# A VectorE wait for the first four message gathers, ahead of the third group of count one-hots

### What does this kernel compute?

```python
def _L0_gnn_ref(x, W_rel, b_rel, W_self, b_self, edge_src, edge_dst, edge_type, node_type):
    xr = jnp.einsum('nd,rde->rne', x, W_rel)
    msg = xr[edge_type, edge_src] + b_rel[edge_type]
    agg = jax.ops.segment_sum(msg, edge_dst, num_segments=N_NODES)
    xs = jnp.einsum('nd,tde->tne', x, W_self)
    h_self = xs[node_type, jnp.arange(N_NODES)] + b_self[node_type]
    return jax.nn.relu(h_self + agg)
...
def _L1_gnn_ref(x, edge_index, W_l, W_r, b, ln_g, ln_b):
    cnt = jax.ops.segment_sum(jnp.ones((src.shape[0],), x.dtype), tgt, num_segments=n)
    inv_cnt = (1.0 / jnp.maximum(cnt, 1.0))[:, None]
    for i in range(W_l.shape[0]):
        agg = jax.ops.segment_sum(x[src], tgt, num_segments=n) * inv_cnt
        ...
```

### What does the change do?

VectorE waits, behind the low parts of weight 3 and ahead of the third group of count one-hots, until two semaphores stand at 32. Each of them is counted up by 16 by each of two gathers, so that the first four gathers have landed then.

```diff
             for g in range(NCF):
                 if g == 2:
                     w_lows(3)
+                    v.wait_ge(gath[0], 32)
+                    v.wait_ge(gath[1], 32)
                 count_onehots(g)
                 if g == 0:
                     v.wait_ge(rec_rows, 1)
```

### Where does the old version spend its time?

One profiled execution on the slowest core, in us unless ns is written; L12 is line 12 of the kernel. 1 busy time (PEld: TensorE's weight loads), 2 busy tenths in 40 slices (PEclk: granted clock), 3 DMA queues, 4 the chain that ended last, 5 costly groups with the idle time before them and its releaser, 6 DMA issues.

```text
span 874.2 us, 12026 instructions
## 1 busy us (share of the span) xinstructions
PE 783.1 (90%) x3566; PEld 597.7 (68%) x3566; DVE 702.2 (80%) x1253; ACT 543.0 (62%) x1034; POOL 286.7 (33%) x230
## 2 busy tenths in 40 slices
PE   2979899899889889978998989989999989999895
PEld 1657566477467668755776867777777867779674
DVE  7999856799866968896898778977789778898635
ACT  2298213566564423555897678876788777875656
POOL 3000387877300000037660067500774018620000
PEclk9999899999889999997999999999999999999998
DMA  5323246788572340418993199922997239951101
GB/s 117 111 73 107 73 127 187 222 255 250 152 259 94 112 132 1 158 47 171 205 224 114 40 215 218 221 97 59 224 227 183 85 111 210 216 133 50 48 6 54
DMA packets 61329, 122.12 MB, mean 140 GB/s; under 512 B 9096, under 2 KB 22698, under 8 KB 61269
## 3 DMA queue, kind: packets, MB, share of 16 engines
q0 software_dynamic: 22096, 52.18, 27.4%
q1 hardware_dynamic: 39173, 69.17, 25.2%
HBM read 105.60 MB, written 15.73 MB: 139 GB/s over the span
## 4 chain that ended last, share of the span: by engine, by line
PE 60%; DVE 24%; ACT 10%; issue 3%; DMA 2%; SPq 0%; ACTq 0%; DVEq 0%
PE ps L1038 11%; PE ps L707 11%; PE ps L1021 8%; PE ps L1077 6%; DVE z_parts L1949 6%; PE ps L1062 6%; PE ps L815 4%; PE ps L906 3%; DVE gathered_parts L1697 2%; PE ps L960 2%; DVE w L1457 2%; PE ps L699 2%; ACT slot_recs L1141 2%; ACT queued L1293 2%; PE ps L844 2%
## 5 line engine op out<-in xcount | busy, mean ns | idle before, releaser
L679 POOL DMA_INDIRECT queued<-node_rows,srci x92 | 145.2, 1578 | 200.7 <-DMA node_rows<-work 152.3
L1038 PE MATMUL ps<-z_parts,onehot_dst 128*125 128x512 f32 x664 | 190.7, 398 | 1.3 <-DVE z_parts L1949 1.0
L1949 DVE SCALAR_TENSOR_TENSOR z_parts<-ps,z_parts 128x512 fp32r<-128x512 f32 x216 | 145.7, 687 | 33.4 <-ACT z_parts L1349 28.7
L707 PE MATMUL ps<-w,xT 128*125 128x512 f32 x660 | 165.7, 402 | 4.4 <-DVE w L1457 3.4
L1349 ACT ACTIVATE z_parts<-ps 128x512 fp32r<-128x512 f32 x216 | 127.8, 598 | 49.3 <-PE ps L1021 43.4
L1038 PEld LDWEIGHTS ps<-z_parts,onehot_dst 128*125 128x125 f32 x664 | 120.7, 186 | 39.6 <-issue 11.6
L707 PEld LDWEIGHTS ps<-w,xT 128*125 128x125 f32 x660 | 122.5, 189 | 34.9 <-issue 5.5
L1021 PE MATMUL ps<-x_parts,gather_lhs 128*128 x408 | 130.7, 402 | 5.1 <-DVE z_parts L1949 5.1
L1021 PEld LDWEIGHTS ps<-x_parts,gather_lhs 128*128 128x128 f32 x408 | 77.0, 190 | 26.0 <-issue 8.1
L673 POOL DMA_INDIRECT gathered<-rel_rows,rowi x75 | 78.6, 1049 | 22.9 <-issue 21.6
L1949 DVE SCALAR_TENSOR_TENSOR z_parts<-queued,z_parts 128x512 fp32r<-128x512 f32 x116 | 79.3, 684 | 6.2 <-ACT z_parts L1349 5.9
(11 more groups left out here) (285 smaller groups left out, 1132.3 us busy)
## 6 DMA issues: line engine op xcount, KB each, us to landing
w_stage<-in_weights SPq DMA_DIRECT2D x88, 256.0 KB, 3.6
onehot_dst<-onehot_rows SPq DMA_DIRECT2D x80, 250.0 KB, 5.0
onehot_rows<-onehot_dst SPq DMA_DIRECT2D x20, 250.0 KB, 2.5
gather_lhs<-edge_src_rows SPq DMA_DIRECT2D x8, 432.0 KB, 8.1
node_rows<-work SPq DMA_DIRECT2D x20, 160.0 KB, 2.0
queued<-node_rows,srci POOLq DMA_INDIRECT x116, 6.5
node_rows<-work SPq DMA_DIRECT2D x20, 90.0 KB, 2.0
rel_rows<-rel_rows_out SPq DMA_DIRECT2D x10, 160.0 KB, 1.9
```

The source lines that it names most:

```text
L679: gp.indirect_dma_start(Q[k % QR][:, :], None, xb_d, row, compute_op=ALU.add)\
L707: mm = pe.matmul(ps[0:R, bank, :], lt[:, a, k, n * R:(n + 1) * R], w[:, b, k, :], start=first and k == 0 and (a, b) == THREE[0], stop=last ...
L1038: mm = pe.matmul(psf[0:R, bass.ds(d, D)], S[:, j // SK % SR, j % SK, :], Z[:, g % ZR, a, :], start=False, stop=False, skip_group_check=True)
L1949: v.scalar_tensor_tensor(out=Z[:, g % ZR, LO, :], in0=of, scalar=0.0, in1=Z[:, g % ZR, HI, :].bitcast(F32), op0=ALU.max, op1=ALU.subtract) ...
```

### How long did it take before?

| what | before |
|---|---|
| device time, median of 3 runs | 879.39 us (877.69 to 880.87) |
| the profiled execution's own time | 875.96 us |
| its span | 874.2 us |
| mean granted TensorE clock | 0.968 |
| TensorE matmul busy | 783.1 us (90%) |
| VectorE busy | 702.2 us (80%) |
| ScalarE busy | 543.0 us (62%) |
| GpSimd busy | 286.7 us (33%) |
| 75 of the 83 gathers of L673, mean of one | 1049 ns |
| chain that ended last | PE 60%, DVE 24%, ACT 10% |

### What was expected?

TensorE was taken to bound this stretch, with VectorE's one-hots feeding its count matmuls. A 4.3 us stall, with no credit for earlier gathers, gave 879.4 + 4.3 = 883.7 us, range 881.3 to 886.5.

### Faster or slower?

Run time went up by 0.92%.

The changed kernel takes 890.15 us (median of 11 runs, 883.41 to 893.38) against 881.22 us of the kernel before in the same comparison (11 runs, 876.83 to 883.11). The ratio is 1.0092, with a 95% interval of 1.0061 to 1.0123: it is slower by 8.1 us (0.0092 x 881), between 5.4 and 10.8. The two medians themselves lie 8.9 us apart; the text goes by the ratio. Forecast were 883.7 us and a range up to 886.5.

A forecast was written before the change was run, and what follows sets the result against it.

The forecast's parts named there:

- the first gather's 16.6 us were VectorE's doing, and not its own: GpSimd's first gather, shut out by VectorE's gapless work, ends near 108.0; if slow by itself, stall about 14 us, 893.5 us, 7%.
- When VectorE goes on and how long TensorE stalls: Third count group: fourth gather landed at 114.6, one-hots ready at 119.7, TensorE wants them at 115.4, stall 4.3 us.
- nothing is added behind the stall: Count phase after the third group: later one-hots have more slack, so the message loop starts only about 4.3 us later.
- the early gathers give nothing back: Message loop: gathers run some 5 us earlier, but ScalarE waits only 2.0 us for them, late, so nothing is credited.

### Why the direction was right and the size wrong

**The cause of the outcome.** The wait holds VectorE for 7.54 us ahead of the third group of count one-hots. In the kernel before VectorE started them at 107.0, wrote the two in 5.1 us, and TensorE wanted them at 115.4, so there were 3.4 us to spare. TensorE therefore stands still for 4.0 us, and then works at the lower clock. Its first matmul of the rest edges comes 7.1 us later, of a measured loss of 8.1 us (5.4 to 10.8). With the same pause one place later, behind the third group, TensorE waited 0.57 us and the kernel was slower by 3.5 us (1.2 to 5.8) instead of 8.1; with the pause filled by VectorE work instead of the wait, the loss was the same 8.1 us.

**That the first gather's 16.6 us were VectorE's doing, and not its own: right.** With VectorE idle from 106.3 us the instruction ended at 107.24 and took 6.39 us; with VectorE kept busy for longer it took 23.78. The Trainium skill's page "SBUF — State Buffer", section "SBUF: two separate sides", says that the descriptors of a DMA issued by GpSimd are written by GpSimd's cores, that a VectorE instruction in a two-port mode locks them out of the port pair that both share, and that the transfer then only looks slow. In that the instruction was shut out by VectorE the trace agrees: it ends 0.92 to 0.93 us after VectorE's last one in every run. The section has the pair held for one whole instruction; here the gather stayed shut out across the borders of many, and the measurement decides. The instructions in question were TENSOR_TENSOR; in which mode they ran and which port it was, no run shows.

**When VectorE goes on and how long TensorE stalls: right.** VectorE went on at 113.86 in a trace that is 0.8 us ahead, against a forecast of 114.6. The stall was forecast as 4.3 us and is 4.0. A further 0.6 us came from the clock rising later ahead of the stall, in that execution.

**That nothing is added behind the stall: wrong, and the step that failed.** The prediction said that the later one-hots have slack and so nothing is added behind the stall; it took the matmuls there at the durations of the kernel before. After 4.0 us without work the granted clock was 0.54 from 120 to 126 us, where it had been 1.00 in the kernel before, and nine matmuls of the self term took 1.62 to 1.64 us for each three instead of 0.94. From the third group's first matmul to the first of the rest it was 8.8 us instead of 6.4, 2.4 us more. That the stall does it was shown by 15 matmuls of zeros in its place: granted 1.00, 6.5 us for that stretch, and the rest matmuls 4.9 us late instead of 7.1. The page "TensorE: Matmul & The Clock Gate" of the Trainium skill, section "Part 1: The HAM clock gate", says that the gate has two levels, set by how busy the array has lately been; by that rule the trace agrees. The kernel before showed the lower clock too, at 106 to 112 us, granted 0.55, where TensorE waited 1.1 and 2.0 us for VectorE at 104.8 and 107.2; it could have been read there.

**That the early gathers give nothing back: right.** With the gathers 17 us later than in the changed kernel, and VectorE's pause the same, the ratio was 1.0092 in both.

**Where the sum stands.** 4.0 us stall, 2.4 us half clock and 0.6 us of a later rise make 7.0 of the 7.1 us seen, and these arrive at the end of the message loop as 7.0. The forecast's own 4.3 us with the 2.4 would have been 886.1 us, against 887.5 by the measured ratio (879.4 x 1.0092). The last 1 to 1.5 us of the measured times (8.1, and 9.0 when the changed kernel was measured again) are open. Every edited kernel came out 0.7 to 2.8 us above its own local delay. For five of the eight traces most of that is seen: the message loop took 1.6 to 2.1 us more than in the first trace of before, at a granted clock of 0.68 instead of 0.89 over 16 us of it. This may also be what hides the gain of the kept clock, which the totals don't show (1.0088 against 1.0092); that part rests on the traces. Both kinds of loop occur with the same code, and the unchanged kernel against itself came out 2.0 us (-0.3 to 4.2) slow, so chance may be all of it; a fixed cost of any shift of the schedule isn't excluded either. The 14.6 us between the spans of the first two traces mislead: 4.4 us of them are a quick execution of the kernel before, whose second trace has a span of 878.6 us instead of 874.2.

### What carries over to other kernels?

Before an engine is made to wait, count forward to when its consumer needs the next product: nearly the same pause (7.5 and 7.7 us) cost TensorE 4.0 us ahead of the third group and 0.6 us behind it, where VectorE had idle time of its own. Price a new stall of TensorE of some us as the stall and the matmuls behind it at half clock, here 4.0 + 2.4 us in one trace and 5.5 + 1.6 in another (behind a stall of 0.6 us the clock stayed at 1.00); a stretch of the trace at the lower clock behind an earlier wait gives the rate. An engine that is shut out is no loss by itself: GpSimd was, for 16.6 us, and getting its gathers 10 us earlier gave nothing back.

### What did the runs show of the hardware?

- The first gather ended only when VectorE had fallen idle, 0.92 to 0.93 us after its last instruction, in runs where the gather took 6.39, 11.34, 16.60 and 23.78 us, although VectorE's work was many instructions in a row. Later gathers got in between two of them: one issued at 115.70 took 1.55 us and ended 0.8 us after the border between two one-hots at 116.4. Why the first cannot was not tried.
- The time from a gather's issue to its landing isn't fixed. The second gather needed 4.2 us in the changed kernel, 6.1 us in its second trace and 5.4 us with the wait for two gathers, each time just behind four weight loads of 256 KB (in the last of these the DMA engines were busy for 0.84 of the time and moved 269 GB/s from 106 to 112 us); the third and fourth of the changed kernel's first trace needed 3.6 and 3.7. That the weight loads do it is likely, and wasn't tried.
- A stall of 3.6 to 5.5 us of TensorE was followed by the lower clock in all four traces that have one, and one of 0.57 us, or 1.24 us behind matmuls of zeros, was not.
- The same code differs between executions: 752.4 and 756.5 us from the first rest matmul to the end, and a stall of 4.0 or 5.5 us at the same wait. In the message loop three equal matmuls took 0.96 us in one trace of the unchanged kernel and 1.64 us in the other. One pair of traces can't price a change of 1%; the local stretch around it can.
